# One core, four blocks in a software pipeline: the last attention's front in another bank, 64-column scores in the first, two additions moved to GpSimd, and a new order of the parts

## Chip, cores and metric

One core of a Trainium2 chip. The metric is the device time of one execution in microseconds; with several cores it would be the slowest core's, here there is one. Engines are named as in the profile: PE (TensorE), DVE (VectorE), ACT (ScalarE), POOL (GpSimd), SP (SyncE, which only issues transfers).

## What is computed

The input x is 128 sequences of 64 tokens with 128 features, float32, with a context of the same shape and a mask. Four blocks follow one another, each with a residual addition and a LayerNorm before it. The letters in front are the kernel's names for them.

```python
x = x + L0_xattn(layernorm(x), ctx, ctx)     # a: one head of 128, softmax over 64 keys
x = x + L0_ffn(layernorm(x))                 # b, z: 8 heads of 64; per head, values and outputs
                                             #   gated by the 2 best of 5 experts
x = x + L1_xattn(layernorm(x), ctx, ctx, m)  # c: 16 heads of 8, mask on the keys
x = x + L1_ffn(layernorm(x))                 # d: quantised linear to 512, convolution over 3
                                             #   tokens, silu, quantised linear to 128
```

In b the value of a head is the sum over five experts of gate times x @ Wv[e]; z weighs the attention's result by the output experts' mask, sums over heads, and multiplies by Wo.

## The kernel before

The 8192 tokens are 64 tiles of 128 rows, two sequences each. Each engine has a program of its own, a table of pairs (lag, part) that `run` walks: in pass n the part works on tile n - lag. So in one pass a is at work on tile n, b on n - 1 and n - 2, z on n - 3, c on n - 3 and n - 4, and d on n - 4 and n - 5. The passes -1 to 68 cover all tiles; the middle ones are a loop of two passes per turn. Inside an engine the order of the table is the order of execution, and nothing is reordered: a part that waits holds everything behind it. Between engines there is one semaphore per event (`need` waits, `sig` counts up). The order around the change is therefore five hand-written tables, at the end of each engine's function.

PSUM is eight banks: bA for a, b0, b1, b2 for b and z, c0 and c1 for c, d0 and d1 for d. Most intermediate tiles have one buffer, the streams x, x1, x2, x3 and y two.

The parts that the change and the prediction speak of:

- a (`a_turn`, `a_proj`, `a_scores`, `a_turnp`, `a_mix` on PE): the scores are 128 x 128 for two sequences; a small product with batch_b adds a large negative number where query and key belong to different sequences.
- b: `b_compare`, `b_ranks`, `b_masks`, `b_vgates` on DVE (L890 to L907) make the gates b_wv. `b_vprod` on POOL (L344) multiplies them with the values into b_VP, five experts wide. `b_vsum` on DVE (L934, L936, L938) adds the five up in three additions, b_V1, b_V2 and b_V. `b_values` on PE reads b_V; ACT copies its result to b_O; DVE makes b_r and b_cf (L942, L947).
- z: `z_prod` on POOL (L352) makes z_P from b_O and b_cf, `z_sum` on DVE (L925 to L929) adds it up to z_Z, PE turns it (`z_turn`), ACT copies z_ZT, PE multiplies (`z_down`).
- c: `c_turn`, `c_proj`, `c_scores` on PE; `c_spread` on DVE makes c_KM (L962); two groups of exponentials on ACT (L457), two of turns (`c_turnp0`, `c_turnp1`), `c_values`, `c_turno`, `c_down`.
- d: `rstd_x3` on POOL (L323) is the power -1/2 for the LayerNorm; `d_norm` (L1006), `d_absmax` to `d_unscale` on DVE make d_q, `d_turn` on PE turns it, `d_hidden` is the convolution.
- The LayerNorms of x, x1 and x2 share one power on POOL (`ln_pow`, L330) with `ln_vareps` and `ln_negmean` on DVE (L862, L867) and one normalisation each on ACT (L493).

```python
def need(eng, name, count):
    if not isinstance(count, int):
        eng.wait_ge(ev[name], count)
```

Of the kernel before, what the change touches and what calls it, by code (L numbers as in the profile page):

```python
# [1099 lines left out]
```

## Time and profile before

| | us |
|---|---|
| median of 3 runs | 1315.16 (1312.47 to 1316.79) |
| the profiled execution, its own time | 1313.4 |
| its span | 1311.5 |
| PE busy | 1183.2 |
| DVE busy | 1125.4 |
| ACT busy | 1001.2 |
| POOL busy | 730.7 |

The span runs from the first to the last instruction. The busy times are sums over the whole span. The granted TensorE clock is 0.977 of full speed in the mean and 1.00 in the middle passes. Transfers keep the DMA engines at 5% of their time. The rows further down are lines of the timeline (start in us from the span's start, duration in us, engine, line, operation, output<-inputs, shapes, count, and in brackets the idle time before it with what ended it) or of the grouped views.

### The profile page before, as it was taken

The page shows a single profiled execution, that of the slowest core. Times are in us where ns is not written, and L with a number is a line of the kernel's source. Part 1 is how long each engine was busy: PE and PEld are TensorE (multiplying, and loading weights), DVE is VectorE, ACT ScalarE, POOL GpSimd, SP SyncE. Part 2 cuts the span into 40 slices and gives each one's busy share as a digit, 9 for nine tenths or more (in the row PEclk, how much of TensorE's full clock was granted, in tenths as well). Part 3 has the DMA queues.
Part 4 walks back from the last instruction along what each step waited for, and adds up shares of the span by engine and source line. Part 5 has one row for each costly group of instructions (what it writes and reads, how often), then busy time and mean ns, then how long its engine had stood idle before and what let it go on. Part 6 is the DMA issues. An engine that isn't in the chain of part 4 may idle for free.

```text
span 1311.5 us, 36778 instructions
## 1 busy us (share of the span) xinstructions
PE 1183.2 (90%) x12884; PEld 870.6 (66%) x12884; DVE 1125.4 (86%) x3503; ACT 1001.2 (76%) x3586; POOL 730.7 (56%) x404
## 2 busy tenths in 40 slices
PE   3689999999999999999999999999999999999875
PEld 2566766766776676677667667766766776676642
DVE  4678998899899889989988998998898899898852
ACT  2478888788888878878887887888788787877742
POOL 1556556655655665565566556556655655655520
PEclk9799999999999999999999999999999999999976
DMA  3000000000000000000000000000000000000000
GB/s 86 11 10 17 12 17 16 8 16 16 12 12 16 16 8 16 16 11 14 16 16 8 16 16 12 13 16 16 8 16 16 10 14 16 16 8 14 10 3 6
DMA packets 45099, 19.72 MB, mean 15 GB/s; under 512 B 9541, under 2 KB 44679, under 8 KB 45066
## 3 DMA queue, kind: packets, MB, share of 16 engines
q1 hardware_dynamic: 44202, 19.03, 5.2%
q8 instruction: 19, 0.31, 0.1%
q10 hardware_dynamic: 864, 0.26, 0.1%
q14 instruction: 14, 0.11, 0.0%
HBM read 15.08 MB, written 4.19 MB: 15 GB/s over the span
## 4 chain that ended last, share of the span: by engine, by line
PE 51%; ACT 33%; DVE 8%; issue 4%; POOL 2%; SPq 1%; DMA 0%; DVEq 0%; POOLq 0%
PE bank L553 40%; ACT c_E L457 15%; PE bank L556 11%; ACT b_E L441 8%; ACT d_XP L370 3%; ACT b_PT L370 2%; POOL ln_r L330 2%; ACT b_O L370 2%; ACT b_xn L493 1%; DVE ln_mv L855 1%; ACT c_OT L370 1%; SPq L273 1%; DVE b_cmp L890 1%; DVE d_s L981 0%; DVE b_cmp L891 0%
## 5 line engine op out<-in xcount | busy, mean ns | idle before, releaser
L352 POOL TENSOR_TENSOR z_P<-b_O,b_cf 128x2560 f32<-128x2560 f32 x64 | 290.7, 4542 | 26.6 <-DVE b_cf L947 26.6
L344 POOL TENSOR_TENSOR b_VP<-b_wv,b_GX 128x2560 f32<-128x2560 f32 x64 | 286.6, 4479 | 23.5 <-DVE b_wv L907 23.5
L336 POOL TENSOR_TENSOR a_xb<-xin,a_bv 128x128 f32<-128x128 f32 x64 | 29.0, 453 | 402.2 <-DVE x L882 402.2
L457 ACT ACTIVATE c_E<-bank,c_max 128x64 f32<-128x64 f32 x1024 | 232.4, 412 | 1.1 <-DVE c_max L918 1.1
L553 PE MATMUL bank<-W1K,d_XP 128*128 128x512 f32 x384 | 189.1, 630 | 0.0
L370 ACT ACTIVATE b_O<-bank 128x260 f32<-128x260 f32 x128 | 42.6, 385 | 139.9 <-PE bank L553 139.9
L553 PEld LDWEIGHTS bank<-W1K,d_XP 128*128 128x128 f32 x384 | 70.0, 196 | 79.7 <-issue 79.7
L441 ACT ACTIVATE b_E<-bank,b_max 128x64 f32<-128x64 f32 x512 | 116.0, 410 | 3.4 <-DVE b_max L913 3.4
L330 POOL TENSOR_TENSOR ln_r<-ln_v,halfneg 128x3 f32<-128x3 f32 x68 | 58.6, 862 | 87.7 <-DVE ln_v L862 84.5
L925 DVE TENSOR_TENSOR z<-z_P 128x1280 f32<-128x1280 f32 x64 | 102.2, 1597 | 0.0
L918 DVE TENSOR_REDUCE c_max<-bank 128x8 f32<-128x512 f32 x128 | 87.7, 685 | 12.2 <-PE bank L553 12.2
L370 ACT ACTIVATE c_PT<-bank 128x512 f32<-128x512 f32 x128 | 90.2, 706 | 7.9 <-PE bank L556 7.9
L890 DVE TENSOR_TENSOR b_cmp<-bank,b_GX 128x64 f32<-128x64 f32 (+3 forms) x256 | 56.0, 223 | 36.5 <-ACT b_GX L370 36.5
L934 DVE TENSOR_TENSOR b_V<-b_VP 128x1024 f32<-128x1024 f32 x64 | 78.0, 1218 | 2.0 <-POOL b_VP L344 2.0
L556 PE MATMUL bank<-ident,c_E 128*128 128x128 f32 x512 | 77.8, 275 | 0.0
L370 ACT ACTIVATE d_XP<-bank 128x126 f32<-128x126 f32 (+1 forms) x192 | 39.2, 277 | 50.0 <-PE bank L556 50.0
L553 PE MATMUL bank<-b_K,b_Q 64*64 64x64 f32 x2048 | 73.5, 221 | 2.0 <-ACT b_K L370 2.0
L553 PE MATMUL bank<-b_V,b_PT 64*64 64x65 f32 x2048 | 74.6, 222 | 0.2 <-DVE b_V L938 0.2
L553 PE MATMUL bank<-c_V,c_PT 128*64 128x18 f32 x2048 | 71.3, 212 | 0.7 <-ACT c_PT L370 0.7
L556 PE MATMUL bank<-ident,z_Z 128*128 128x128 f32 x192 | 34.7, 291 | 40.7 <-ACT b_PT L370 38.7
L553 PE MATMUL bank<-c_KM,c_Q 32*64 32x256 f32 x1024 | 70.8, 391 | 0.0
L553 PEld LDWEIGHTS bank<-b_K,b_Q 64*64 64x64 f32 x2048 | 64.8, 134 | 9.0 <-issue 2.7
(172 smaller groups left out, 3368.1 us busy)
## 6 DMA issues: line engine op xcount, KB each, us to landing
cin<-ctx_dram SPq DMA_DIRECT2D x128, 64.0 KB, 1.9
xin<-x_dram SPq DMA_DIRECT2D x64, 64.0 KB, 1.8
out_dram<-y SPq DMA_DIRECT2D x64, 64.0 KB, 1.6
mrow<-mask_dram SPq DMA_DIRECT2D x64, 4.1 KB
m_wk<-m_wk_dram SPq DMA_DIRECT2D x1, 256.0 KB, 3.3
m_wq<-m_wq_dram SPq DMA_DIRECT2D x1, 256.0 KB, 3.6
w1raw<-w_dram SPq DMA_DIRECT2D x1, 256.0 KB
w2raw<-w_dram SPq DMA_DIRECT2D x1, 256.0 KB
```

The source lines that it names most:

```text
L330: sig(nc.gpsimd.tensor_tensor(ln_r[i][:, :], ln_v[:, :], halfneg[:, 0:1].broadcast_to([P, len(LN)]), ALU.pow), "ln_rstd")
L344: sig(nc.gpsimd.tensor_tensor(b_VP[:, :, :, :], g, v, ALU.mult), "b_VP")
L352: sig(nc.gpsimd.tensor_tensor(z_P[:, :, :, :], a, c, ALU.mult), "z_ZP")
L370: return sig(nc.scalar.activation(o, i_, ACT.Copy), name)
L441: last = nc.scalar.activation(b_E[:, g * SEQ:(g + 1) * SEQ], b0[:, g * SEQ:(g + 1) * SEQ], ACT.Exp, bias=b_max[:, g:g + 1])
L457: last = nc.scalar.activation(c_E[:, h, g % J4, g // J4, :], bk[:, g * SEQ:(g + 1) * SEQ], ACT.Exp, bias=c_max[:, h, g:g + 1])
L553: return nc.tensor.matmul(o, l, r, start=start, stop=stop)
L556: return nc.tensor.transpose(o, a, ident[:, :])
L890: v.tensor_tensor(b_cmp[:, :, 0:E - d, d - 1], raw[:, :, d:E], g[:, :, 0:E - d], ALU.is_gt)
L918: sig(v.tensor_reduce(c_max[:, b, :], bk[:, :].rearrange("p (j k) -> p j k", j=J1), AX, ALU.max, negate=True), f"c_max{b}")
L925: sig(v.tensor_tensor(z_1[:, :, :, :], z_P[:, :, 0:4, :], z_P[:, :, 4:8, :], ALU.add), "z_1")
L934: sig(v.tensor_tensor(b_V1[:, :, :, :], b_VP[:, :, 0:2, :], b_VP[:, :, 2:4, :], ALU.add), "b_V1")
```

## The change

It does five things.

1. c's front moves from bank c0 to c1: `c_turn` writes c1, the three projections of `c_proj` go to c1 (keys first), and `c_turn` no longer waits for c_x3. `c_turno` moves to the end of c0. Two c_V buffers replace one, and events are regrouped.
2. a's attention is done per sequence: `a_scores` is two products of 64 x 64 without the batch_b product, the exponential is over 64 columns, `a_turnp` and `a_mix` are two products each on 64 rows.
3. The second and third addition of `b_vsum` go to POOL as `b_vadd`.
4. The constant batch_b with its load and its cast goes.
5. All five tables are in a new order.

```diff
         def c_turn(t, i):
             need(pe, "c_xn", t + 1)
             pe.wait_ge(c_in[i], tile_dmas(t, i))
-            need(pe, "c_x3", t)
-            turn(c0[:, 0:P], c_xn[:, :])
-            sig(turn(c0[:, P:2 * P], cin1[i][:, :]), "c_T")
+            turn(c1[:, 0:P], c_xn[:, :])
+            sig(turn(c1[:, P:2 * P], cin1[i][:, :]), "c_T")
...
         def c_proj(t, i):
             need(pe, "c_XT", t + 1)
-            mm(c0[:, 0:P], c_wq[:, :], c_XT[:, 0, :])
-            sig(mm(c1[:, 0:P], c_wk[:, :], c_XT[:, 1, :]), "c_k")
-            sig(mm(c0[:, 2 * P:3 * P], c_XT[:, 1, :], c_wv[:, :]), "c_qkv")
+            mm(c1[:, P:2 * P], c_wk[:, :], c_XT[:, 1, :])
+            mm(c1[:, 0:P], c_wq[:, :], c_XT[:, 0, :])
+            sig(mm(c1[:, 2 * P:3 * P], c_XT[:, 1, :], c_wv[:, :]), "c_qkv")
...
         def a_scores(t, i):
             need(pe, "a_v", t + 1)
-            mm(bA[:, 0:P], a_Q[:, :], a_K[:, :], True, False)
-            sig(mm(bA[:, 0:P], batch_b[:, 0, :], batch_b[:, 1, :], False, True), "a_S")
+            for b in range(2):
+                rows = slice(64 * b, 64 * b + 64)
+                last = mm(bA[rows, 0:SEQ], a_Q[:, rows], a_K[:, rows])
+            sig(last, "a_S")
...
         def a_turnp(t, i):
             need(pe, "a_P", t + 1)
-            sig(turn(bA[:, P:2 * P], a_P[:, :]), "a_PT")
+            gate(pe, "pe")
+            for b in range(2):
+                rows = slice(64 * b, 64 * b + 64)
+                last = mm(bA[rows, P:P + SEQ], a_P[rows, :], ident[rows, rows])
+            sig(last, "a_PT")
 
         def a_mix(t, i):
             need(pe, "a_PTs", t + 1)
-            sig(mm(bA[:, 2 * P:3 * P], a_PT[:, :], a_V[:, :]), "a_O")
+            gate(pe, "pe")
+            for b in range(2):
+                rows = slice(64 * b, 64 * b + 64)
+                last = mm(bA[rows, 2 * P:3 * P], a_PT[rows, :], a_V[rows, :])
+            sig(last, "a_O")
...
+        def b_vadd(t, i):
+
+            need(pool, "b_V1", t + 1)
+            sig(nc.gpsimd.tensor_tensor(b_V2[:, :, :], b_V1[:, :, 0, :], b_V1[:, :, 1, :], ALU.add), "b_V2")
+            need(pool, "b_V2", t + 1)
+            sig(nc.gpsimd.tensor_tensor(b_V[:, :, 0:DH], b_V2[:, :, :], b_VP[:, :, 4, :], ALU.add), "b_V")
...
         run(pool, [
-            (-1, first), (5, rstd_x3), (4, c_bias_add), (2, b_vprod), (0, a_bias), (1, ln_pow), (1, late),
-            (2, z_prod)])
+            (5, c_bias_add), (2, ln_pow), (3, z_prod), (5, rstd_x3), (2, b_vprod), (2, b_vadd), (0, a_bias),
+            (-1, first), (1, late)])
```

The tables as the built programs have them, in one pass of the loop. First DVE, from the gates of b (b_cmp, b_rank, b_mask, b_wv) to d's quantised input d_q; bank is PSUM, a_small the negated row maximum of a, st_x the statistics of a LayerNorm. Before:

```order
L891 TENSOR_TENSOR b_cmp<-bank,b_GX 128x16
L872 TENSOR_REDUCE a_small<-bank 128x1
L897 TENSOR_REDUCE b_rank<-b_cmp 128x80
L962 SCALAR_TENSOR_TENSOR c_KM<-bank,c_bk,jmask 128x512
L901 TENSOR_SCALAR b_mask<-b_rank 128x80
L1006 TENSOR_SCALAR bank<-x_0,st_x 128x128
L907 SCALAR_TENSOR_TENSOR b_wv<-b_th,b_mask 128x40
L981 TENSOR_REDUCE d_s<-bank 128x1
```

Now:

```order
L904 TENSOR_TENSOR b_cmp<-bank,b_GX 128x16
L971 SCALAR_TENSOR_TENSOR c_KM<-bank,c_bk,jmask 128x512
L858 TENSOR_SCALAR st_x<-st_x 128x1
L910 TENSOR_REDUCE b_rank<-b_cmp 128x80
L914 TENSOR_SCALAR b_mask<-b_rank 128x80
L885 TENSOR_REDUCE a_small<-bank 128x1
L920 SCALAR_TENSOR_TENSOR b_wv<-b_th,b_mask 128x40
L1015 TENSOR_SCALAR bank<-x_0,st_x 128x128
L990 TENSOR_REDUCE d_s<-bank 128x1
```

a's maximum moved from ahead of b_rank to behind b_mask, b_wv from behind d_norm (L1006, now L1015) to ahead of it, and c_KM to ahead of b_rank.

Second PE, from the turn of c's result (c_ON) to d_turng (d_g). Before:

```order
L556 MATMUL bank<-ident,a_xn 128x128
L556 MATMUL bank<-ident,cin 128x128
L553 MATMUL bank<-c_wo,c_OT 64x128 x4
L556 MATMUL bank<-ident,b_xn 128x128
L553 MATMUL bank<-a_XT,a_wq 128x128
L553 MATMUL bank<-a_XT,a_wk 128x128
L553 MATMUL bank<-a_wv,a_XT 128x128
```

Now:

```order
L560 MATMUL bank<-c_wo,c_OT 64x128 x4
L563 MATMUL bank<-ident,b_xn 128x128
L181 REGISTER_ALU
L563 MATMUL bank<-ident,a_xn 128x128
L563 MATMUL bank<-ident,cin 128x128
L572 ISA
L563 MATMUL bank<-ident,c_xn 128x128
L563 MATMUL bank<-ident,cin_1 128x128
```

The turns of a_xn and cin stood ahead of c_down (c_wo, c_OT) and now stand behind it and behind b's turn; a's projections are now further down, behind c's and d_turng.

Third POOL, one pass. Before:

```order
L323 TENSOR_TENSOR st_x<-st_x,halfneg 128x1
L355 TENSOR_TENSOR c_xb<-x_1,c_bias 128x128
L344 TENSOR_TENSOR b_VP<-b_wv,b_GX 128x2560
L336 TENSOR_TENSOR a_xb<-xin,a_bv 128x128
L330 TENSOR_TENSOR ln_r<-ln_v,halfneg 128x3
L352 TENSOR_TENSOR z_P<-b_O,b_cf 128x2560
```

Now:

```order
L323 TENSOR_TENSOR st_x<-st_x,halfneg 128x1
L344 TENSOR_TENSOR b_VP<-b_wv,b_GX 128x2560
L349 TENSOR_TENSOR b_V<-b_V 128x512
L351 TENSOR_TENSOR b_V<-b_V,b_VP 128x8x64
L336 TENSOR_TENSOR a_xb<-xin,a_bv 128x128
L362 TENSOR_TENSOR c_xb<-x_0,c_bias 128x128
L330 TENSOR_TENSOR ln_r<-ln_v,halfneg 128x3
```

The two additions are new behind b_VP, and c_xb moved from ahead of b_VP to behind a_xb.

On DVE `ln_negmean` moved ahead of `b_recips`, and on PE `c_turnp0` ahead of `b_turnp`. On ACT `a_qkvs` moved behind `d_gt` and `b_tanh`, `a_exp` behind `b_ks` and `b_qs`, and `c_masks` ahead of `c_norm`.

## Rows read from the trace of the kernel before

**Rows 1.** Busy time of the engines, share of the span, and instructions

```profile
PE 1183.2 (90%) x12884; PEld 870.6 (66%) x12884; DVE 1125.4 (86%) x3503; ACT 1001.2 (76%) x3586; POOL 730.7 (56%) x404
```

**Rows 2.** The chain that ended last, share of the span by engine

```profile
PE 51%; ACT 33%; DVE 8%; issue 4%; POOL 2%; SPq 1%; DMA 0%; DVEq 0%; POOLq 0%
```

**Rows 3.** z_P from 60 to 1250 us: min, median, max ns, first, last start

```profile
L352 POOL TENSOR_TENSOR z_P<-b_O,b_cf x63: 4535/4542/4547, 62.3 to 1249.9; 128x2560 f32<-128x2560 f32 x63
```

**Rows 4.** Timeline of one pass, 656 to 675 us: start, duration, engine

```profile
656.09 4.54 POOL L352 TENSOR_TENSOR z_P<-b_O,b_cf 128x2560 f32<-128x2560 f32 x1 [0.39 <-DVE b_cf L947]
...
660.59 0.55 POOL L323 TENSOR_TENSOR st_x<-st_x,halfneg 128x1 f32<-128x1 f32 x1
...
661.13 0.19 DVE L901 TENSOR_SCALAR b_mask<-b_rank 128x80 f32<-128x80 f32 x1
661.24 0.40 DVE L1006 TENSOR_SCALAR bank<-x,st_x 128x128 f32<-128x128 f32 x1
...
661.83 4.48 POOL L344 TENSOR_TENSOR b_VP<-b_wv,b_GX 128x2560 f32<-128x2560 f32 x1 [0.19 <-DVE b_wv L907]
...
662.79 0.35 DVE L1014 TENSOR_SCALAR d_q<-bank,d_s 128x128 f32<-128x128 f32 x1
...
663.21 0.33 PE L556 MATMUL bank<-ident,d_q 128*128 128x128 f32 x1
...
664.06 1.76 ACT L457 ACTIVATE c_E<-bank,c_max 128x64 f32<-128x64 f32 x8
...
667.21 1.88 ACT L457 ACTIVATE c_E<-bank,c_max 128x64 f32<-128x64 f32 x8
...
668.03 0.60 PE L556 MATMUL bank<-ident,b_E 128*128 128x128 f32 x4
...
668.46 0.60 PE L556 MATMUL bank<-ident,c_E 128*128 128x128 f32 x4
...
668.78 0.80 ACT L370 ACTIVATE b_PT<-bank 128x512 f32<-128x512 f32 x1
...
669.72 0.52 PE L556 MATMUL bank<-ident,z_Z 128*128 128x128 f32 x3 [0.66 <-ACT b_PT L370]
...
670.28 0.49 ACT L370 ACTIVATE z_ZT<-bank 128x384 f32<-128x384 f32 x1
...
672.73 1.15 PE L553 MATMUL bank<-b_V,b_PT 64*64 64x65 f32 x32
...
673.93 0.67 ACT L370 ACTIVATE b_O<-bank 128x260 f32<-128x260 f32 x2 [2.12 <-PE bank L553]
...
674.62 0.20 DVE L942 RECIPROCAL b_r<-b_O 128x8 f32<-128x8 f32 x1 [0.17 <-ACT b_O L370]
...
674.83 0.16 DVE L867 SCALAR_TENSOR_TENSOR ln_n<-ln_mv,ln_r 128x3 f32<-128x3 f32 x1
...
674.91 0.66 PE L553 MATMUL bank<-c_wo,c_OT 64*64 64x128 f32 x8 [0.48 <-ACT c_OT L370]
674.91 0.19 DVE L947 TENSOR_TENSOR b_cf<-b_mask,b_r 128x40 f32<-128x40 f32 x1
```

**Rows 5.** Timeline of a pass with a longer b_mask, 928.5 to 929.1 us

```profile
928.58 0.46 POOL L355 TENSOR_TENSOR c_xb<-x,c_bias 128x128 f32<-128x128 f32 x1
...
928.62 0.47 DVE L901 TENSOR_SCALAR b_mask<-b_rank 128x80 f32<-128x80 f32 x1
...
929.02 0.40 DVE L1006 TENSOR_SCALAR bank<-x,st_x 128x128 f32<-128x128 f32 x1
```

**Rows 6.** Groups by line, all passes: busy us, mean ns, idle before

```profile
L938 DVE TENSOR_TENSOR b_V<-b_V,b_VP 128x512 f32<-128x512 f32 x64 | 44.3, 692 | 2.2
...
L336 POOL TENSOR_TENSOR a_xb<-xin,a_bv 128x128 f32<-128x128 f32 x64 | 29.0, 453 | 402.2 <-DVE x L882 402.2
```

**Rows 7.** Timeline of the first attention's scores, 658.7 to 659.3 us

```profile
658.74 0.39 PE L553 MATMUL bank<-a_K,a_Q 128*128 128x128 f32 x2
...
659.22 0.49 PE L553 MATMUL bank<-c_XT,c_wq 128*128 128x128 f32 x2
```

More of the change, by code:

```diff
@@ L282, in load1 @@
             def load1(t, i):
+                need(sp, "c_T", t - 1)
                 need(sp, "c_ng", t - 1)
@@ L291, in _ @@
             run(sp, [
-                (-1, load), (-1, first), (2, load1), (0, late), (5, store)])
+                (-1, load), (-1, first), (2, load1), (5, store), (0, late)])
             for i in range(2):
@@ L297, in _ @@
         def _(pool):
-            fills = ((c_V[:, :, :, :], 0.0),
+            fills = (*((a[:, :, :, :], 0.0) for a in c_V),
                      (z_Z[:, XV:ZW], 0.0), (m_wo[DH:P, 2, :], 0.0), (d_XP[:, :, :], 0.0),
@@ L734, in _ @@
             run(pe, [
-                (4, c_turnp0), (3, z_turn), (4, late_end), (4, c_turnp1), (1, a_mix), (3, z_down), (3, late_rest),
-                (4, c_values), (2, b_values), (4, c_turno), (0, a_turn), (0, first), (2, late_taps), (4, c_down),
-                (1, b_turn), (0, a_proj), (3, c_turn), (1, b_gatevals), (5, d_turng), (0, a_scores),
-                (0, late_sums), (3, c_proj), (1, b_queries), (1, b_keys), (3, c_scores), (4, d_turn), (5, d_down),
-                (1, b_scores), (0, a_turnp), (4, d_hidden), (1, b_turnp)])
+                (4, c_values), (2, b_values), (4, c_turno), (4, c_down), (1, b_turn), (0, a_turn), (-1, first),
+                (3, c_turn), (1, b_gatevals), (3, c_proj), (5, d_turng), (0, a_proj), (3, late_end),
+                (1, b_queries), (0, a_scores), (0, late_sums), (1, b_keys), (3, c_scores), (4, d_turn),
+                (5, d_down), (1, b_scores), (0, a_turnp), (4, d_hidden), (3, c_turnp0), (1, b_turnp),
+                (1, late_taps), (2, z_turn), (3, c_turnp1), (0, a_mix), (2, z_down), (2, late_rest)])
         @block.vector
         def _(dve):
-            dve.wait_ge(zeroed, 12)
+            dve.wait_ge(zeroed, 15)
             v = nc.vector
@@ L934, in b_vsum @@
                 sig(v.tensor_tensor(b_V1[:, :, :, :], b_VP[:, :, 0:2, :], b_VP[:, :, 2:4, :], ALU.add), "b_V1")
-                need(dve, "b_V1", t + 1)
-                sig(v.tensor_tensor(b_V2[:, :, :], b_V1[:, :, 0, :], b_V1[:, :, 1, :], ALU.add), "b_V2")
-                need(dve, "b_V2", t + 1)
-                sig(v.tensor_tensor(b_V[:, :, 0:DH], b_V2[:, :, :], b_VP[:, :, 4, :], ALU.add), "b_V")
             def b_recips(t, i):
```

76 lines of the change are left out of this document (36 added, 40 removed).

## The prediction

> **What bounds the kernel now.** I read the page's busy times first, then the chain that ended last, and then the timeline of one pass. The busy times show no full engine: TensorE 90%, VectorE 86%, ScalarE 76%, GpSimd 56% [rows 1]. So four queues wait for one another, and the question is which waits close into a ring. The chain crosses between PE (51%) and ACT (33%), with DVE and POOL in short pieces [rows 2]. GpSimd's product z_P runs once per pass, 63 recorded between 62.3 and 1249.9 us: (1249.9 - 62.3) / 62 = 19.155 us per pass [rows 3].
>
> The timeline of one pass gives the ring, link by link [rows 4]. z_P starts at 656.09 and takes 4.54; behind it in GpSimd's queue stands the last LayerNorm's power (st_x, L323, 660.59 to 661.14). DVE then starts b_mask at 661.13, and d_norm (L1006), which needs the power, at 661.24. Six dependent DVE steps end with d_q at 662.79 + 0.35 = 663.14, PE turns d_q at 663.21, ACT copies it and does 24 exponentials from 664.06 to 667.21 + 1.88 = 669.09, then copies b_PT, done at 669.58. PE turns z_Z at 669.72, ACT copies z_ZT (670.28), PE goes through z_down and both value products (b_values from 672.73), ACT copies b_O (673.93 to 674.60), DVE takes b_r (674.62) and b_cf (674.91), and z_P starts again at 675.18. That is 675.18 - 656.09 = 19.09 us, the whole pass, with no slack in it above about 0.15. PE's queue lies close beside it (d_turn follows c_scores without a gap), but a change that only takes work off PE or DVE cannot shorten the ring.
>
> A second look explains 19.155 against 19.09. In some passes b_mask takes 0.47 instead of 0.19: it starts at 928.62, just after c_xb on GpSimd (928.58, 0.46 long, ends 929.04), and ends at 929.09; d_norm slips with it [rows 5]. So DVE's b_mask stood still until GpSimd's instruction was over. The Trainium skill (SBUF — State Buffer, section Who interferes with whom) says this of a VectorE tensor_scalar in a two-port mode: it and a GpSimd instruction block one another, and who starts first holds the port for the whole instruction. The trace agrees, with 0.47 us for 0.19.
>
> **The change, part by part.** Each price is for one pass; 62 passes count.
>
> *Work removed.* DVE loses two additions of 0.69 [rows 6], 1.38 us. PE loses the batch_b product and half of the first attention's score columns: from a_scores at 658.74 to c_proj at 659.22 are 0.48 now [rows 7], and I estimate 0.15 to 0.2 for two products of 64 columns; the two other small products lose about 0.1 each. None of these stands in the ring, so they count 0. (The z_down that follows a_mix waits for z_ZT, which ends at 670.77, so a faster a_mix gives nothing either.) If the ring were not there they would be worth up to 0.4 on PE; that is a rival below.
>
> *Two additions on GpSimd.* a_xb, an addition of 128 elements, takes 0.453 [rows 6]; z_P, 2560 elements, 4.54 [rows 4]. That is (4.54 - 0.453) / 2432 = 1.68 ns an element, so 512 elements cost 0.453 + 384 x 0.00168 = 1.10; bounds 0.69 (DVE's time for it) and 1.5. Two take 2.2. They start when b_V1 ends. DVE now reaches z_sum earlier by about 0.45, but b_VP then still runs on GpSimd for some 0.4 (4.48 from its start, [rows 4]); for the worse case I let z_sum wait for b_VP's end, as b_mask waits for c_xb. Then b_V1 ends about 0.1 after z_turn starts, b_V is ready 2.3 to 2.5 after it, and b_values starts 672.73 - 669.72 = 3.01 after it: cover, by 0.5. Cost 0. If an addition took 1.5, the slack would be gone. Behind b_vadd in GpSimd's queue wait a_xb, c_xb and the three-stream power; that power is wanted about 4.0 after z_turn, so 0.4 of cover remains.
> The Trainium skill (GPSIMD Engine Reference, section Elementwise — side-by-side cycle accounting) gives 2.6 cycles an element for a two-input operation and advises VectorE for such work; by it 512 elements at 1.2 GHz are an estimated 1.1 us, two additions 2.2, and would be covered as well.
>
> *c's front in the second bank.* c_turn no longer waits for c_x3, and c_proj stands ahead of d_turng. In the ring neither appears: count 0. a_turn stood in PE's gap before c_down (c_down has 0.48 of idle time before it, [rows 4]) and now comes later, so about 0.25 of the gap is no longer filled. With a_scores cheaper by 0.3 to 0.35 and a possible wait for a_V (a_qkvs now stands behind d_gt on ACT) of about 0.2, PE reaches d_turn at the same time as before within 0.1: count 0, bounds -0.2 and +0.3.
>
> *DVE's order before d_norm.* This is the first term. Before, d_norm starts 661.24 - 661.14 = 0.10 after the power's end. Now b_ranks and b_mask come earlier, and a_max and b_wv stand between b_mask and d_norm. Counting from b_GX, b_mask would be ready some 0.3 before the power ends; if it is held until then, as beside c_xb, its successor starts at about the power's end, a_max takes a slot of 0.13 and b_wv one of 0.12: d_norm comes 0.23 after the power, +0.13. b_wv no longer fills a gap inside the d chain, but that gap is d_norm's own result and stays. If b_mask isn't held, a_max is still bounded by a_scores, and the term is about 0 to 0.05. Upper end, if a_scores comes late: +0.3. I take +0.13, since rows 5 show the hold.
>
> *ln_negmean ahead of b_recips.* Second term. b_r starts at 674.62, right after b_O; ln_n comes at 674.83 and fits before b_cf [rows 4]. Now ln_n is first, and it waits for the power on GpSimd. The statistics are in order earlier by 0.1 to 0.2 in the new order, so ln_n should start about when b_O ends: b_r slips by 0.1 and b_cf gains 0.04 back. +0.06, bounds 0 and +0.25 (ln_n where it is now).
>
> *c_turnp0 ahead of b_turnp.* b_E's turn runs from 668.03 to 668.63 and the exponentials end at 669.09; c_E's turn takes a slot of 0.43 [rows 4]. Put first, it moves b_E's turn to end at about 669.05. b_PT can still be copied as soon as ACT is free: 0, upper end +0.1.
>
> *c_xb moved* behind a_bias, away from b_mask: the 0.28 stalls of rows 5 go. Worth what the mean has above the undisturbed pass, 19.155 - 19.09, less the 0.02 by which undisturbed passes differ: -0.05.
>
> Everything else (a smaller exponential on ACT, where 2.12 us are idle before b_O, one constant load and one setup copy fewer, SP's store ahead of the late weights) is covered by those idle stretches: 0. Ramps: 0, bounds -3 and +3 us in all.
>
> Sum: +0.13 + 0.06 + 0 - 0.05 = +0.14 less rounding, call it +0.13; 62 x 0.13 = +8 us. Against the profiled execution's 1313.4 that is **1321 us**. The median of the three runs is 1315.2, 1.8 above the profiled one; 1321 is slower than either. A measurement of this kernel tells about 0.3% (4 us) from no change.
>
> **Rivals.**
> *A, no change:* b_mask is not held or is early, ln_n is in time; only the vanished stalls and a few hundredths are left. 0 +- 0.06 per pass: 1310 to 1317. For it: each of my two terms is a matter of 0.1 us in queues that run nearly level.
> *B, faster:* PE's queue, not the ring, is what decides (90% busy, d_turn without a gap behind c_scores), and the ring follows it. Then the removed 0.3 on a_scores and 0.1 to 0.2 on the others count: 62 x 0.3 = 19, 1295; it decides if c_scores now ends before d_q and the ring moves with it. Against it: the ring closes at 19.09 without PE's middle part.
> *C, GpSimd late:* b_V comes after 3.0 from z_turn. With 1.5 per addition plus the hold, b_values slips 0.3: 62 x 0.3 + 8, 1340.
> *D, PE's new gaps:* the unfilled gap and the wait for a_V exceed what a_scores saves, +0.25: 1329.
>
> **How the numbers follow.** Forecast 0.34, A 0.26, B 0.24, C 0.08, D 0.08. The upper bounds of the terms reach 1342, the lower ones and half of B reach 1301. Slower by over 0.3%: forecast less a small part, C and D, 0.48; within: 0.26; faster: 0.26.
>
> **What the new profile would show.** Forecast: d_norm 0.2 or more after the end of st_x's power; b_mask at 0.3 us or longer; z_P's spacing 19.2 to 19.3; b_V's second addition over before b_values starts. A or B: spacing at or under 19.15, d_norm within 0.1 of the power. C: b_values idle on b_V (POOL). D: PE idle before a_scores or c_down by more than 0.7 together while DVE waits. The forecast is wrong if the exponentials' chain from d_turn to z_turn (669.72 - 663.21 = 6.51) becomes shorter, since I hold it fixed.

## The result, and the profile after

The changed kernel takes **1378.6 us** (median of 4 runs, 1376.9 to 1379.1) against 1315.9 for the kernel before (1312.5 to 1316.8): ratio **1.0472** (95% interval 1.0449 to 1.0496). It is slower, as forecast, but by 63 us and not by 6 to 8, far outside the range.

The page of the kernel after, busy times:

```profile
PE 1195.8 (87%) x13268; PEld 864.1 (63%) x13268; DVE 1032.8 (75%) x3374; ACT 1005.8 (73%) x3586; POOL 890.4 (65%) x535
```

Against [rows 1] DVE lost 93 us of work and POOL gained 160. PE has 12.6 us more, although the change takes products away. No engine is full: the time went into waits. z_P by tile (min, median, max ns, first and last start):

```profile
L359 POOL TENSOR_TENSOR z_P<-b_O,b_cf x63: 4538/4542/4547, 63.4 to 1316.3; 128x2560 f32<-128x2560 f32 x63
```

(1316.3 - 63.4) / 62 = 20.21 us per pass, where [rows 3] gave 19.155: +1.053, times 62 is 65.3, and the spans differ by 1377.2 - 1311.5 = 65.7. So the whole loss is in the pass. A pass of the kernel after, from its timeline:

```profile
656.82 0.29 ACT L377 ACTIVATE a_V<-bank 128x128 f32<-128x128 f32 x1
...
656.99 0.55 POOL L323 TENSOR_TENSOR st_x<-st_x,halfneg 128x1 f32<-128x1 f32 x1
657.08 0.20 DVE L914 TENSOR_SCALAR b_mask<-b_rank 128x80 f32<-128x80 f32 x1
657.16 0.34 PE L560 MATMUL bank<-a_K,a_Q 128*64 128x64 f32 x4
657.43 1.16 PE L560 MATMUL bank<-b_XT,m_wk 128*128 128x128 f32 x8
657.54 0.22 DVE L885 TENSOR_REDUCE a_small<-bank 128x1 f32<-128x64 f32 x1 [0.26 <-PE bank L560]
...
657.79 0.41 DVE L1015 TENSOR_SCALAR bank<-x,st_x 128x128 f32<-128x128 f32 x1
...
658.83 1.09 PE L560 MATMUL bank<-c_KM,c_Q 32*64 32x256 f32 x16
...
659.34 0.35 DVE L1023 TENSOR_SCALAR d_q<-bank,d_s 128x128 f32<-128x128 f32 x1
...
659.86 0.33 PE L563 MATMUL bank<-ident,d_q 128*128 128x128 f32 x1
...
663.87 1.89 ACT L464 ACTIVATE c_E<-bank,c_max 128x64 f32<-128x64 f32 x8
...
665.15 0.60 PE L563 MATMUL bank<-ident,b_E 128*128 128x128 f32 x4
665.79 0.60 ACT L377 ACTIVATE b_PT<-bank 128x512 f32<-128x512 f32 x1
...
666.38 1.27 POOL L349 TENSOR_TENSOR b_V<-b_V 128x512 f32<-128x512 f32 x1 [3.94 <-DVE b_V L947]
...
666.53 0.52 PE L563 MATMUL bank<-ident,z_Z 128*128 128x128 f32 x3 [0.78 <-ACT b_PT L377]
...
666.88 0.60 PE L563 MATMUL bank<-ident,c_E 128*128 128x128 f32 x4
...
667.09 0.49 ACT L377 ACTIVATE z_ZT<-bank 128x384 f32<-128x384 f32 x1
...
667.41 0.44 PE L560 MATMUL bank<-a_V,a_PT 64*64 64x128 f32 x4
...
667.73 1.27 POOL L351 TENSOR_TENSOR b_V<-b_V,b_VP 128x512 f32<-128x512 f32 x1
667.78 0.94 PE L560 MATMUL bank<-m_wo,z_ZT 128*128 128x128 f32 x6
...
672.63 4.54 POOL L359 TENSOR_TENSOR z_P<-b_O,b_cf 128x2560 f32<-128x2560 f32 x1 [0.62 <-DVE b_cf L956]
```

d_q ends at 659.69, but d_turn starts at 659.86, behind c_scores (658.83 + 1.09): PE's queue, not DVE's chain, releases the exponentials, and that queue is late. The marks below are means over the some 50 passes of each trace that lie between 210 and 1170 us, in us from the start of z_turn (z_Z's turn); "middle" is gatevals to d_turn, and "three together" is the run a_front_head_turns further down:

| | before | after | head_old | turns_old | a_front | three together | old_order | before_cfront |
|---|---|---|---|---|---|---|---|---|
| z_down | 1.11 | 1.25 | 1.25 | 1.25 | 1.25 | 1.25 | 1.27 | 1.11 |
| b_turn | 5.91 | 6.29 | 6.05 | 6.29 | 6.33 | 6.05 | 6.06 | 5.92 |
| gatevals | 6.97 | 7.23 | 6.99 | 7.23 | 7.39 | 7.10 | 7.12 | 6.97 |
| d_turn | 12.69 | 13.52 | 13.28 | 13.52 | 13.38 | 13.10 | 13.15 | 13.07 |
| middle | 5.72 | 6.29 | 6.29 | 6.29 | 6.00 | 5.99 | 6.03 | 6.10 |
| d_turn to z_turn | 6.46 | 6.67 | 6.67 | 6.51 | 6.67 | 6.51 | 6.46 | 6.48 |
| whole pass | 19.15 | 20.19 | 19.95 | 20.02 | 20.05 | 19.60 | 19.61 | 19.55 |

(Single passes differ from these by up to 0.1: those of the kernel after alternate, 20.13 and 20.24 long, and the timeline above is one of the shorter.) After against before: z_down +0.14, from there to b_turn +0.24, to gatevals -0.11, middle +0.57, d_turn to z_turn +0.21. Together +1.04 of the 1.05 measured. Four stages of five grew.

The middle, from the start of each part on PE to the start of the next, again as means:

| | before | after | three together | before_cfront |
|---|---|---|---|---|
| gatevals | 0.71 | 0.67 | 1.10 | 0.72 |
| c_proj | 0.77 | 0.73 | 0.77 | 0.77 |
| d_turng | 0.49 | 0.44 | 0.44 | 0.49 |
| a_proj | ahead of gatevals | 0.67 | ahead of gatevals | ahead of gatevals |
| a_scores | 0.47 | 0.26 | 0.26 | 0.47 |
| b_queries | 0.89 | 1.08 | 0.99 | 0.89 |
| b_keys | 0.99 | 1.09 | 1.09 | 1.41 |
| c_scores | 1.39 | 1.34 | 1.34 | 1.34 |

So the middle of the kernel after is longer because a_proj's 0.67 now lies in it, and because b_queries' slot (+0.19, with a wait for a_V behind it) and b_keys' (+0.10) grew. a_scores gives back 0.21, the others 0.18.

### The profile page after: what moved, and what is told of

The parts are those of the page before. It is cut to its first block and busy times, and to the rows that moved or that the text cites. A ratio compares the mean times of both kernels' runs of the same rounds, so it can differ in the third digit from the quotient of the medians.

```text
span 1377.2 us, 37700 instructions
## 1 busy us (share of the span) xinstructions
PE 1195.8 (87%) x13268; PEld 864.1 (63%) x13268; DVE 1032.8 (75%) x3374; ACT 1005.8 (73%) x3586; POOL 890.4 (65%) x535
## 5 line engine op out<-in xcount | busy, mean ns | idle before, releaser
L349 POOL TENSOR_TENSOR b_V<-b_V 128x512 f32<-128x512 f32 x64 | 81.5, 1273 | 249.9 <-DVE b_V L947 249.9
L962 DVE TENSOR_TENSOR x<-bank,x 128x128 f32<-128x128 f32 x64 | 18.7, 292 | 161.2 <-PE bank L560 161.2
L938 DVE TENSOR_TENSOR z<-z_P 128x1280 f32<-128x1280 f32 x64 | 105.4, 1646 | 0.0
L563 PEld LDWEIGHTS bank<-ident,c_E 128*128 128x128 f32 x512 | 62.4, 142 | 35.5 <-issue 34.0
L351 POOL TENSOR_TENSOR b_V<-b_V,b_VP 128x512 f32<-128x512 f32 x64 | 81.2, 1269 | 5.0
L377 ACT ACTIVATE c_PT<-bank 128x512 f32<-128x512 f32 x128 | 77.5, 607 | 7.5 <-PE bank L563 7.5
L478 ACT ACTIVATE d_GT<-bank,neground 128x512 bf16<-128x512 f32 x64 | 44.0, 687 | 51.9 <-PE bank L563 51.9
```

Of the source, the lines that this page charges most:

```text
L349: sig(nc.gpsimd.tensor_tensor(b_V2[:, :, :], b_V1[:, :, 0, :], b_V1[:, :, 1, :], ALU.add), "b_V2")
L351: sig(nc.gpsimd.tensor_tensor(b_V[:, :, 0:DH], b_V2[:, :, :], b_VP[:, :, 4, :], ALU.add), "b_V")
L377: return sig(nc.scalar.activation(o, i_, ACT.Copy), name)
L563: return nc.tensor.transpose(o, a, ident[:, :])
L938: sig(v.tensor_tensor(z_1[:, :, :, :], z_P[:, :, 0:4, :], z_P[:, :, 4:8, :], ALU.add), "z_1")
```

## The experiments

Ratios are to the kernel before.

**The additions.** adds_dve takes both back to DVE in the changed kernel; before_adds_pool makes only this part of the change.

```diff
-                (5, rstd_x3), (2, b_vprod), (2, b_vadd), (0, a_bias),
+                (5, rstd_x3), (2, b_vprod), (0, a_bias),
```

> The changed kernel with the two additions back on DVE (0.69 each instead of 1.27 on POOL). Theory L and theory P: DVE has 2.45 us idle before z_end, the additions fit there, nothing is gained or lost: 1373 to 1382. Theory G (GpSimd's additions hold back the LayerNorm power or b_values): the spacing falls by 0.3 or more, under 1360.

1379.0 us, 1.0487 (1.0469 to 1.0504): the same time. In the changed kernel the additions cost nothing.

```diff
-                (-1, first), (5, rstd_x3), (4, c_bias_add), (2, b_vprod), (0, a_bias), (1, ln_pow), (1, late),
+                (-1, first), (5, rstd_x3), (4, c_bias_add), (2, b_vprod), (2, b_vadd), (0, a_bias), (1, ln_pow), (1, late),
```

> The kernel before with only the two additions moved to POOL, all tables as they were. In its order b_V1 ends at 670.18, so b_V comes at about 672.8 instead of 671.6, and b_values wants it at 672.7; a_xb and the LayerNorm power come behind. Theories L and P: small, 1314 to 1325. Theory G: 1340 and above.

1326.1 us, 1.0092 (1.0075 to 1.0109). The timeline of before_adds_pool shows why they do cost there:

```profile
659.29 1.27 POOL L349 TENSOR_TENSOR b_V<-b_V 128x512 f32<-128x512 f32 x1 [3.95 <-DVE b_V L941]
660.63 1.27 POOL L351 TENSOR_TENSOR b_V<-b_V,b_VP 128x512 f32<-128x512 f32 x1
...
662.05 1.15 PE L560 MATMUL bank<-b_V,b_PT 64*64 64x65 f32 x32 [0.24 <-POOL b_V L351]
```

Two additions take 2.61 from the first start to the last end, not 2.2, and b_values starts 3.30 after z_turn in the mean and not 3.02. In the kernel after, the second addition is over at 669.00, 2.47 after z_turn, and b_values is reached 3.16 after it. The new order makes this cover, and not the longer pass: the second addition starts 1.20 after z_turn there, against 1.89 in before_adds_pool and still 1.85 in old_order, whose pass is 19.61 long.

**The new orders, undone one at a time.** head_old puts DVE's parts from z_end to b_coef in the old order:

```diff
-                (3, z_end), (1, a_end), (-1, bn_x), (1, bn_x1), (3, bn_x2), (1, aggr_x1), (-1, aggr_x),
-                (4, c_recips), (3, aggr_x2), (1, ln_vareps), (4, c_normalise), (5, d_silu), (1, ln_negmean),
-                (2, b_recips), (2, b_coef),
+                (3, z_end), (-1, bn_x), (1, a_end), (3, bn_x2), (4, c_recips), (1, bn_x1), (3, aggr_x2), (-1, aggr_x),
+                (1, aggr_x1), (4, c_normalise), (1, ln_vareps), (5, d_silu), (2, b_recips), (1, ln_negmean),
+                (2, b_coef),
```

> The changed kernel, but DVE's table has its first 17 parts in the order of before: bn_x between z_end and a_end, b_recips ahead of ln_negmean, aggr_x1 after c_recips. Theory L (the LayerNorm power comes late because a_end stands right behind z_end, and b_recips now waits for it): ln_v starts 0.3 to 0.4 us nearer to z_turn, b_r starts within 0.1 of b_O's end, the spacing of z_P falls from 20.18 to 19.5 to 19.7, time 1340 to 1350. Theory P (PE's new order makes the delay, the LayerNorm only follows): the spacing falls by less than 0.2, time above 1365.

1365.8 us, 1.0394 (1.0376 to 1.0411): 13 us back, and b_turn is 0.24 earlier (table). Theory L has the right place, but the place holds a fifth of the loss; it had put 1340 to 1350. The timeline of head_old:

```profile
643.30 0.29 DVE L962 TENSOR_TENSOR x<-bank,x 128x128 f32<-128x128 f32 x1 [2.45 <-PE bank L560]
643.51 0.28 DVE L843 BATCH_NORM_STATS2 st_x<-xin 128x6 f32<-128x128 f32 x1
643.73 0.35 DVE L895 SCALAR_TENSOR_TENSOR x<-bank,a_small,a_xb 128x128 f32<-128x128 f32 x1
...
645.29 0.17 DVE L875 TENSOR_SCALAR ln_v<-ln_mv 128x3 f32<-128x3 f32 x1
```

Here a bn_x, which needs nothing, lies between z_end and a_end, and ln_v starts 1.99 after z_end. The same lines of the kernel after:

```profile
668.75 0.29 DVE L962 TENSOR_TENSOR x<-bank,x 128x128 f32<-128x128 f32 x1 [2.45 <-PE bank L560]
669.19 0.35 DVE L895 SCALAR_TENSOR_TENSOR x<-bank,a_small,a_xb 128x128 f32<-128x128 f32 x1
...
670.89 0.17 DVE L875 TENSOR_SCALAR ln_v<-ln_mv 128x3 f32<-128x3 f32 x1 [0.21 <-DVE ln_mv L868]
```

a_end stands directly behind z_end and starts 0.44 after it instead of having bn_x in that gap, and ln_v waits 0.21 for the last ln_mv, as no work is left between them: 2.14 after z_end. The passes of both kernels alternate, 1.89 and 1.99 in head_old, 2.14 and 2.22 in the kernel after, so ln_v is 0.24 later in the mean. ln_n then waits 0.18 for the power, and b_r behind it starts at 672.12 although b_O was complete at 671.55: z_P comes 6.10 to 6.19 after z_turn and not 5.61 to 5.70 as in head_old, though no more than 0.24 of it reaches b_turn and the end of the pass.

turns_old puts b_turnp ahead of c_turnp0 again.

```diff
-                (4, d_hidden), (3, c_turnp0), (1, b_turnp),
+                (4, d_hidden), (1, b_turnp), (3, c_turnp0),
```

> The changed kernel with b_turnp ahead of c_turnp0 on PE, as before. Theory T (the swap costs: b_E's turn ends just when the exponentials end, so b_PT's copy, 0.60, no longer overlaps the last exponential): z_turn comes 0.15 earlier after d_turn, the spacing of z_P falls from 20.18 to about 20.0, 1366 to 1371. If b_PT was bound by the exponentials alone, as the prediction had it: no change, 1376 to 1381.

1367.9 us, 1.0409 (1.0375 to 1.0443): 11 us back. The timeline of turns_old:

```profile
655.02 1.88 ACT L464 ACTIVATE c_E<-bank,c_max 128x64 f32<-128x64 f32 x8
...
655.87 0.60 PE L563 MATMUL bank<-ident,b_E 128*128 128x128 f32 x4
...
656.59 0.80 ACT L377 ACTIVATE b_PT<-bank 128x512 f32<-128x512 f32 x1
...
657.53 0.52 PE L563 MATMUL bank<-ident,z_Z 128*128 128x128 f32 x3 [0.62 <-ACT b_PT L377]
```

The exponentials end at 656.90 and z_turn follows 0.63 later. In the kernel after they end at 665.76 and z_turn follows 0.77 later: b_E's turn ends at 665.75, so b_PT's copy cannot begin its 0.60 under the last exponential. 0.63 is also what [rows 4] has (669.72 - 669.09).

a_early moves a's early parts back (a_turn ahead of c_down, with the two waits that it had there, a_proj ahead of c_turn, a_xt behind c_ot).

```diff
-                (4, c_turno), (4, c_down), (1, b_turn), (0, a_turn), (-1, first),
-                (3, c_turn), (1, b_gatevals), (3, c_proj), (5, d_turng), (0, a_proj), (3, late_end),
+                (4, c_turno), (0, a_turn), (4, c_down), (1, b_turn), (-1, first), (0, a_proj),
+                (3, c_turn), (1, b_gatevals), (3, c_proj), (5, d_turng), (3, late_end),
```

> The changed kernel with a_turn back in front of c_down and a_proj back behind b_turn on PE, and a_xt back behind c_ot on ACT. Theory P (PE's order stands idle for b_xn, c_xn, b_XT and c_XT, and has a_proj in the full part instead): the way from b_gatevals to d_turn shortens by 0.7 to 0.8, the way from b_turn to b_gatevals grows by under 0.3; spacing 19.6 to 19.8, 1340 to 1352. Theory L (the LayerNorm power alone): unchanged within 0.1, 1372 or more.

1387.8 us, 1.0558 (1.0528 to 1.0588): slower still, so undoing PE's order alone gains nothing. Timeline of a_early:

```profile
658.84 0.69 ACT L478 ACTIVATE d_GT<-bank,neground 128x512 bf16<-128x512 f32 x1 [0.67 <-PE bank L563]
...
659.55 0.36 ACT L432 ACTIVATE a_Q<-bank,a_bq 128x128 f32<-128x128 f32 x1
...
660.39 0.34 PE L560 MATMUL bank<-a_K,a_Q 128*64 128x64 f32 x4 [0.69 <-ACT a_V L377]
```

a_proj is over at 656.74, yet a_Q is read at 659.55, since a_qkvs stands behind d_gt and b_tanh on ACT, and d_gt waits 0.67 for d_turng, which stands behind c_proj. a_front therefore also moves a_qkvs on ACT to behind b_xt:

```diff
-                (2, b_tanh), (1, a_qkvs), (4, c_vs), (4, c_qs),
+                (2, b_tanh), (4, c_vs), (4, c_qs),
...
-                (3, c_xt), (1, b_gxs)
+                (0, a_qkvs), (3, c_xt), (1, b_gxs)
```

> As a_early (a_turn and a_proj in their old places on PE), and a_qkvs back behind b_xt on ACT, ahead of c_xt, b_gxs and d_gt. Theory A (the chain b_gatevals, c_proj, d_turng, d_gt, a_qkvs, a_scores sets the end, since a_qkvs stands behind d_gt in ACT's queue): PE's wait of 0.69 for a_V goes, the way from b_gatevals to d_turn falls from 6.30 to about 5.6, spacing 19.4 to 19.7, 1332 to 1352. If it is the LayerNorm power (theory L) or PE's order alone: 1370 or more, as in the run before.

Two executions took 1367.6 and 1368.0 us, at granted clocks of 0.978 and 0.977. A third took 1383.5 at a clock of 0.928 and a fourth 2770, and the reading leaves both out; with the third counted the ratio is 1.0459 (1.0378 to 1.0539), which would not tell this kernel from the changed one. The trace, of the first execution, does: a pass is 20.05 instead of 20.19. Against 1378.6 the two give 11 us back. The expectation had 1332 to 1352 and a middle of 5.6; the wait for a_V went, but the middle is 6.00 instead of 6.29 and no shorter, since c_proj now starts 1.10 after gatevals, behind a wait for c_XT, and gatevals comes 0.16 later:

```profile
PE bank L560 <- ACT c_XT L377: 17.2, 63, 0.5
```

a_front_head_turns adds the edits of head_old and turns_old to it:

```diff
-                (4, d_hidden), (3, c_turnp0), (1, b_turnp),
+                (4, d_hidden), (1, b_turnp), (3, c_turnp0),
...
-                (3, z_end), (1, a_end), (-1, bn_x), (1, bn_x1), (3, bn_x2), (1, aggr_x1), (-1, aggr_x),
+                (3, z_end), (-1, bn_x), (1, a_end), (3, bn_x2), (4, c_recips), (1, bn_x1), (3, aggr_x2), (-1, aggr_x),
```

> As a_front, with DVE's old head (as in head_old) and b_turnp ahead of c_turnp0 (as in turns_old). If the three costs are separate they add: 0.23 and 0.15 per pass less than a_front, spacing 19.1 to 19.3, 1312 to 1330, the time of before. If they hide one another: above 1340.

The three together take 1342.1 us, 1.0201 (1.0170 to 1.0233), 37 us back, where the three alone gave 13 + 11 + 11 = 35. They add up: they lie one behind the other in one ring. (The range for that case, 1312 to 1330, did not follow from its own terms: 62 x 0.38 less than 1368 is 1344.)

27 us are left, 0.45 a pass: 0.14 at z_down, 0.27 in the middle, 0.04 behind d_turn. In the middle it is c_proj's place, by the table of slots: it starts 0.39 later after gatevals, where d_turng used to stand; b_queries and b_keys take 0.10 more each, and a_scores 0.21 less.

**The parts, in the order of before.** old_order has all code of the change but the old tables; b_vadd is put in behind b_vprod, c_vs stands ahead of c_qs and b_ks ahead of b_qs.

```diff
-                (5, c_bias_add), (2, ln_pow), (3, z_prod), (5, rstd_x3), (2, b_vprod), (2, b_vadd), (0, a_bias),
-                (-1, first), (1, late)])
+                (-1, first), (5, rstd_x3), (4, c_bias_add), (2, b_vprod), (2, b_vadd), (0, a_bias), (1, ln_pow), (1, late),
+                (2, z_prod)])
```

> All code changes (front of c in the second bank, 64 columns, additions on POOL) in the order of before on all five engines (only c_vs and c_qs, b_ks and b_qs swapped, as their waits need). Theories L and P say the order alone costs the 4.7%: 1305 to 1325. If a code change itself costs it (Theory G or the gates on PE), it stays above 1345.

1343.9 us, 1.0234 (1.0216 to 1.0252): 28 us are lost without any new order, and the order adds the other 35. Neither range fits: theories L and P, by which the order is the whole cost, and the one by which a code change is (over 1345) each hold for a part.

old_order_adds_dve is the same with the additions on DVE (the edit of adds_dve):

> All of the change but the additions on GpSimd, in the old order (old_order was 1344, 19.61 us per pass). In the kernel before the additions on GpSimd cost 0.16 to 0.2 us per pass, since b_V came late for b_values. If they cost the same in the old order: 19.42 to 19.45 and 1332 to 1334. If the later c_V and c_Q hide that wait, so that the costs don't add up: 19.55 to 19.6 and 1340 to 1343.

1342.0 us, 1.0220 (1.0188 to 1.0251), with b_values 3.17 after z_turn and not 3.27: of the 12 us that the additions cost in the kernel before, no more than 2 are left. b_values slips by 0.10 and not by 0.28, since z_down comes 0.15 later anyway, and b_turn is at 6.06 in both.

before_64col makes only part 2 of the change.

```diff
-                mm(bA[:, 0:P], a_Q[:, :], a_K[:, :], True, False)
-                sig(mm(bA[:, 0:P], batch_b[:, 0, :], batch_b[:, 1, :], False, True), "a_S")
+                for b in range(2):
+                    rows = slice(64 * b, 64 * b + 64)
+                    last = mm(bA[rows, 0:SEQ], a_Q[:, rows], a_K[:, rows])
+                sig(last, "a_S")
```

> The kernel before with only the first attention on 64 columns per sequence, tables as they were (batch_b stays loaded but unused). Theory R (the ring of the prediction, PE's middle part not in it): a_mix with its gate makes z_down 0.15 later, the cheaper a_scores gives nothing, 1316 to 1326. If PE's work counts (rival B): 0.3 less per pass, 1296 to 1304.

1320.4 us, 1.0032 (1.0013 to 1.0051): a small loss where PE has less to multiply. attention_128 undoes part 2 in the changed kernel (the same lines the other way, with a_turnp, a_mix, the exponential and batch_b):

> The changed kernel with the first attention on 128 columns again (one product with batch_b, one turn, one a_mix, an exponential over 128). If the 0.15 us before z_down belongs to the two 64-row products of a_mix and their gate, z_down starts 1.10 after z_turn again and the pass loses up to 0.15: minus 9 us, 1370. Against that a_scores costs 0.2 to 0.3 more on PE in the stretch gatevals to d_turn, where the queue has no gap: plus 12 to 18. Sum by this theory: 1379 to 1388, no gain. If PE has slack in that stretch: 1368 to 1371.

1386.5 us, 1.0558 (1.0524 to 1.0592). Its timeline behind z_turn:

```profile
647.16 0.52 PE L564 MATMUL bank<-ident,z_Z 128*128 128x128 f32 x3 [0.78 <-ACT b_PT L378]
647.52 0.60 PE L564 MATMUL bank<-ident,c_E 128*128 128x128 f32 x4
647.95 0.39 PE L561 MATMUL bank<-a_V,a_PT 128*128 128x128 f32 x2
648.26 0.38 PE L561 MATMUL bank<-m_wo,z_ZT 128*128 128x128 f32 x1
```

a_mix starts 0.43 after c_E's turn (0.53 in the kernel after, 666.88 to 667.41) and z_down 0.31 after a_mix (0.37 there), 1.10 after z_turn instead of 1.25. So the 0.15 is part 2: two products on 64 rows with a gate ahead of them in place of one on 128. Its gain lies in the middle, 6.29 against 6.60. In the kernel before, where d_q comes as late as PE's queue, before_64col gained 0.11 there (a_scores' slot shrank by 0.21, and the one ahead of it grew by 0.10), and a loss of 0.06 a pass was left. How the 0.15 divides between the gate and the products wasn't tried.

**c's front in the second bank.** before_cfront makes only part 1. The bank brings a wait that the kernel before does not have:

```diff
             def c_qs(t, i):
-                need(act, "c_qkv", t + 1)
...
             def c_vs(t, i):
+                need(act, "c_KM", t + 1)
...
-                (3, c_masks), (3, c_qs), (3, c_vs), (0, a_exp)])
+                (3, c_masks), (3, c_vs), (3, c_qs), (0, a_exp)])
```

> The kernel before with only the front of c in the second bank (and c_V doubled; c_vs now waits for c_KM on DVE, c_qs stands behind it). In the kernel with all code changes in the old order, ACT waits 1.2 us per pass for c_KM ahead of c_vs and PE waits for c_Q. Theory W (this wait is what the front costs in the old order): 1325 to 1335. If the front is neutral: 1312 to 1319.

1339.9 us, 1.0191 (1.0162 to 1.0219): 24 us, the largest single part in the order of before, and above the range of theory W. Its timeline:

```profile
654.06 0.74 DVE L962 SCALAR_TENSOR_TENSOR c_KM<-bank,c_bk,jmask 128x512 f32<-128x512 f32 x1
...
654.84 0.59 ACT L371 ACTIVATE c_V<-bank 64x128 f32<-64x128 f32 x2 [1.30 <-DVE c_KM L962]
655.45 0.37 ACT L415 ACTIVATE c_Q<-bank,c_bq 128x128 f32<-128x128 f32 x1
...
655.87 0.39 PE L554 MATMUL bank<-c_ng,onesb 1*128 1x512 bf16 x2 [0.36 <-ACT c_Q L415]
```

Keys, queries and values now lie in one bank, where DVE reads the keys and ACT the rest; c_V waits 1.30 here for DVE's c_KM (82.8 us in all), c_Q stands behind it, and PE idles 0.36 on c_Q with c_scores and d_turn behind. c_scores' first product starts 11.67 after z_turn instead of 11.24. Up to c_KM nothing moved (9.91 after z_turn in both kernels), so neither the bank itself, nor the order of the projections, nor c_KM's wait for all three of them costs anything here. Whether this layout can run without c_V's wait wasn't tried.

cfront_spread_early brings c_KM forward on DVE, ahead of a_max and b_ranks.

```diff
-                (0, a_max), (0, late_scales), (1, b_ranks), (3, c_spread), (1, b_masks)
+                (3, c_spread), (0, a_max), (0, late_scales), (1, b_ranks), (1, b_masks)
```

> As before_cfront, with c_spread on DVE ahead of a_max and b_ranks. Theory W (what the front costs in the old order is ACT's wait for c_KM ahead of c_vs, 1.30 per pass, and PE's for c_Q behind it): c_KM comes 0.65 earlier, the spacing falls from 19.55 to 19.1 to 19.25, 1312 to 1322; a_max and the gates come 0.65 later, which can give some of it back. If the front costs by its bank or its order of projections: it stays at 1335 or more.

1338.7 us, 1.0173 (1.0141 to 1.0206): not the 1312 to 1322 of theory W. In the mean c_scores comes 0.29 earlier and d_norm 0.41 later, and d_turn stays at 13.07. PE now stands idle at d_turn for d_q in every pass, where before_cfront does once:

```profile
PE bank L557 <- DVE d_q L1014: 16.2, 62, 2.8
```

What PE gains, DVE's chain gives back. The wait for c_KM is shown by the trace, but no run has gained its 24 us back.

**What the wait does in the changed kernel.** The time that ACT's c_V waited for c_KM (in all, times, longest), in old_order, in the kernel after, and in the three together:

```profile
ACT c_V L377 <- DVE c_KM L973: 79.0, 64, 1.8
ACT c_V L377 <- DVE c_KM L971: 0.2, 1, 0.2
ACT c_V L377 <- DVE c_KM L973: 3.1, 3, 1.5
```

In the new order the wait is nearly gone: c_proj and c_KM come earlier, and what stands ahead of c_V on ACT (a_qkvs, or in the three together d_gt and b_tanh) ends later. So the 27 us that are left in the three together are not this wait, although old_order loses nearly the same 28 by it. What shows in the middle there is c_proj's wait for c_XT, as in a_front. No run had the new order with c's front in its old bank, so what the front itself costs in the new order is open.

pe_middle_old is the version with the three orders undone, and c_proj and b_queries back behind d_turng and a_scores as well.

```diff
-                (3, c_turn), (1, b_gatevals), (3, c_proj), (5, d_turng), (3, late_end),
-                (1, b_queries), (0, a_scores), (0, late_sums), (1, b_keys),
+                (3, c_turn), (1, b_gatevals), (5, d_turng), (3, late_end), (0, a_scores),
+                (3, c_proj), (1, b_queries), (0, late_sums), (1, b_keys),
```

> This is a_front_head_turns (1342, 19.60 us per pass) with one more edit: on PE c_proj and b_queries go back behind d_turng and a_scores. Theory M (what is left is c_proj standing at c_XT's event with d_turng and a_scores behind it): d_turng comes earlier, the stretch from gatevals to d_turn shrinks by 0.2 to 0.4, 19.2 to 19.4 us per pass, 1317 to 1330. Theory K (what is left comes with the move into bank c1: ScalarE's c_V waits for DVE's c_KM and c_scores waits for c_Q behind it): c_proj later makes c_KM later, so c_V and c_Q come later and the pass stays at 19.55 or above, 1339 to 1348.

1350.7 us, 1.0279 (1.0247 to 1.0311): 9 us slower than 1342.1, against theory M. Timeline:

```profile
664.76 1.09 PE L560 MATMUL bank<-c_KM,c_Q 32*64 32x256 f32 x16
665.77 0.35 DVE L1025 TENSOR_SCALAR d_q<-bank,d_s 128x128 f32<-128x128 f32 x1
666.18 0.33 PE L563 MATMUL bank<-ident,d_q 128*128 128x128 f32 x1 [0.32 <-DVE d_q L1025]
```

c_scores ends at 665.85, but d_turn waits 0.32, until d_q is done at 666.12: a later c_proj made c_KM later, and in the new DVE order b_rank, b_mask and d_norm stand behind c_KM (d_norm 11.26 instead of 11.04 in the mean), and c_V waits for c_KM again, 71.3 us in all. Theory K, with 1339 to 1348, had the direction and not the size. So c_proj early is what the new DVE order needs, and it is paid for with a c_proj that waits for c_XT. The two were one trade.

**c_xb moved.** before_cxb_moved makes only this move.

```diff
-                (-1, first), (5, rstd_x3), (4, c_bias_add), (2, b_vprod), (0, a_bias), (1, ln_pow), (1, late),
+                (-1, first), (5, rstd_x3), (2, b_vprod), (0, a_bias), (4, c_bias_add), (1, ln_pow), (1, late),
```

> The kernel before with only c_bias_add moved behind a_bias on GpSimd, away from b_mask. By the term of the prediction the longer b_mask (0.47) is gone and the mean spacing falls from 19.155 to 19.10: 1309 to 1313. If a late b_mask costs nothing because something else is as late: 1313 to 1318.

1314.4 us, 0.9995 (0.9980 to 1.0010). b_mask by tile:

```profile
L901 DVE TENSOR_SCALAR b_mask<-b_rank x64: 186/192/203, 31.4 to 1237.9; 128x80 f32<-128x80 f32 x64
```

Its longest is 203 ns, where [rows 5] had 0.47 us: the holds are gone. The time is not shorter: nearly all passes stand at 19.11 to 19.15, where the kernel before had 19.07 to 19.13 and eleven of 61 at 19.32 to 19.37. The mean is the same within 0.01.

## Why the prediction was wrong

The sign was right by luck: the two terms that made it, DVE's order before d_norm and ln_negmean, are not what made the kernel slower, apart from a share of DVE's head. The step that failed is the pricing of everything outside the ring at 0, PE's queue above all: the middle grew by 0.57 where the prediction allowed +0.3.

*"None of these stands in the ring, so they count 0."* The ring's links were read rightly, and "PE's queue lies close beside it" was noted, but the margin of each neighbour was never measured. [rows 4] had d_turn at 663.21 with d_q done at 663.14, and c_scores ended at 663.28 (662.19 + 1.09), by its line in the kernel before:

```profile
662.19 1.09 PE L553 MATMUL bank<-c_KM,c_Q 32*64 32x256 f32 x16
```

Two queues are level within about 0.1. So a delay in PE's middle counts in full, and a bound of +0.3 for a stretch in which most parts changed places was too narrow.

*c's front: "In the ring neither appears: count 0."* The diff has a new wait, c_vs on c_KM, and behind it in ACT's queue c_Q, for which c_scores waits. The step priced the wait that went (on c_x3), and not the one that came. In the old order that costs 24 us (before_cfront); in the changed kernel it is covered (0.2 us in all). What of the change's loss is the front's own is not shown.

*"A faster a_mix gives nothing."* True, but it became slower: z_ZT is ready at 667.58 and z_down starts at 667.78. +0.15 counted as 0 (9 us). *a_scores* was put at 0.15 to 0.2 and takes 0.27 (657.16 to 657.43), so it saves 0.21 of the 0.48 of [rows 7] and not 0.3 to 0.35. Its slot in attention_128 is 0.57, so in the new order the change is worth 0.31.

*PE's order, "count 0, bounds -0.2 and +0.3".* The step counted a_turn's gap and not a_proj, whose 0.67 moved from ahead of gatevals into the middle. Moving a's parts back takes 0.30 off the middle and puts 0.16 ahead of it, 0.14 net, 11 us (a_front). Rival D had the right place, but it was one of four such costs. The wait for a_V that the step put at "about 0.2" is there: from the waits of the kernel after,

```profile
PEld bank L560 <- ACT c_XT L377: 28.6, 64, 0.7
...
PEld bank L560 <- ACT a_V L377: 14.3, 63, 1.2
```

0.23 a pass for a_V, which shows as b_queries' 0.19. The wait for c_XT, 0.45 of the weight load's time, the step did not have. Here it loses nothing, as c_proj follows gatevals by 0.67 and d_turng did by 0.71, but it takes 0.39 once a_proj stands ahead again.

*"DVE's order before d_norm", +0.13: not as put.* b_mask runs 657.08 to 657.28 beside the power (656.99 to 657.54): no hold. The Trainium skill (SBUF — State Buffer, section Who interferes with whom) makes the shared port an exclusive lock between the two engines; the trace agrees for the 128 x 128 addition of [rows 5] and does not show it for this 128 x 1 power. d_norm does start 0.25 after the power, held by a_max, which waits 0.26 for a_scores. Since d_q is ready before PE is, none of that sets the end.

*"ln_negmean ahead of b_recips", +0.06.* With the rest of DVE's head it measured 0.24 (head_old), within its upper bound of 0.25; by itself it wasn't tried. "The statistics are in order earlier by 0.1 to 0.2" was wrong: they are 0.24 later, since a_end now waits where bn_x used to fill, and the power follows ln_v.

*c_turnp0 ahead: "0, upper end +0.1".* Measured 0.16. b_E's turn was put at "about 669.05", just when ACT comes free; level is not in cover, and the copy's start then shows.

*The additions.* Counted 0, and 0 in the changed kernel: b_V is ready 2.47 after z_turn, where 2.3 to 2.5 was put. That this fits is two errors that cancel: an addition takes 1.27 and not 1.10 (within the bounds of 0.69 and 1.5), and the first starts 0.15 before z_turn (666.38) where 0.1 after it was put. The Trainium skill (GPSIMD Engine Reference, section Elementwise — side-by-side cycle accounting) has 2.6 cycles an element. The trace's 1.27 us is above the estimated 1.1 us worked out from that. With the additions alone the slip of rival C came about: b_values 0.28 later, 12 us.

*c_xb moved, -0.05.* Nothing (before_cxb_moved). *6.51, "since I hold it fixed":* 6.67, mostly the turns.

Rival B, faster, had PE's queue as the bound. It was right that PE's queue decides in the changed kernel, and wrong in what the change does to it.

The range was too narrow by its own terms as well: "the upper bounds of the terms reach 1342", but +0.3 for PE, +0.3 and +0.25 for DVE's two and +0.1 for the turns are 0.95 a pass, 59 us, and reach 1372 without the ramps.

What was measured: undoing three of the new orders gives 37 of the 63 us back (head 13, turns 11, a's places 11, alone). Of the 27 that are left, 9 are z_down's 0.14, some 17 the middle's 0.27, with c_proj's wait for c_XT as its largest part, and the rest stands behind d_turn. Why b_queries and b_keys take 0.10 longer each is open.

## What to carry to other kernels

In hand-ordered queues, list for every moved or re-banked part the waits that the diff adds, and then what stands behind the waiting instruction; in the order of before, one new wait of ScalarE cost three times the whole loss that was forecast, and in the new order it was covered. So a part's price holds for the order in which it was measured: two kernels that lose the same time can lose it at different waits. Where two queues arrive within 0.1 us of one another, treat both as the bound: neither can be counted as cover, and bringing one forward gains nothing while the other stands (cfront_spread_early, pe_middle_old). Operations that fit exactly into a gap are doing work there: moving them (bn_x, a_turn) opens the gap again and puts their time into a stretch that has none.

## What the hardware showed unexpectedly

- An addition of 512 elements on GpSimd took 1.27 us, one of 128 took 0.45 [rows 6], a product of 2560 took 4.54 [rows 4]: a straight line through the outer two gives 1.10 for 512.
- DVE's b_mask took 0.47 us beside GpSimd's 128 x 128 addition and 0.20 beside its 128 x 1 power, which lasts 0.55.
- a_mix as two products on 64 rows, with the gate, held PE's queue 0.15 us longer than as one on 128 rows.
